# Graph network layers on one core: an early product in even groups, a bias as a product row, node adds inside the message loop

## What was changed

In the gated loop `mix_inputs` of an even group is issued ahead of the turn's `collect` instead of behind it; odd groups keep the order. In both layers the last bias becomes row 96 of the second weight matrix, against a row of ones in the hidden tile. In the message layer x + h is formed tile by tile inside the loop, in 25 adds of 125 x 96 in groups 25 to 49, and the closing section makes relu and residual in one operation that reads PSUM, in place of three. In the gated layer GpSimd's h + bias is gone, and the closing section adds the product to h in place.

```diff
@@ GateInputs
-        self.t = space[0:NP, 6272:6272 + NT * D].rearrange("p (t d) -> p t d", d=D)
-        self.uw2 = m.sb("uw2", [D, D], F32)
-        self.ub2 = m.sb("ub2", [NP, D], F32)
+        self.uw2 = m.sb("uw2", [D + 1, D], F32)
...
-                      (self.ub1[:, :], ub1.unsqueeze(1)), (self.uw2[:, :], uw2), (self.ub2[:, :], row(ub2, NP)),
+                      (self.ub1[:, :], ub1.unsqueeze(1)), (self.uw2[0:D, :], uw2), (self.uw2[D:D + 1, :], row(ub2, 1)),
@@ message_layer
-        w2_sb = m.sb("w2", [D, D], F32)
+        w2_sb = m.sb("w2", [D + 1, D], F32)
-        b2_sb = m.sb("b2", [NP, D], F32)
-        hid = both[0:D, :].rearrange("p (i w) -> p i w", i=2)
+        hid = both[0:D + 1, :].rearrange("p (i w) -> p i w", i=2)
...
-            sp.dma_start(b2_sb[:, :], b2.unsqueeze(0).to_broadcast([NP, D])).then_inc(loaded, 16)
+            sp.dma_start(w2_sb[D:D + 1, :], b2.unsqueeze(0)).then_inc(loaded, 16)
...
             for group in range(NG):
                 add_edges(group)
+                if group == JOIN:
+                    link(nc.vector.memset(hid[D:D + 1, :, :], 1.0))
+                if JOIN < group <= JOIN + NT:
+                    j = group - JOIN - 1
+                    nc.vector.tensor_tensor(x[:, j, :], x[:, j, :], h[:, j, :], ALU.add)
                 steps = make_onehots(group)
...
                 got = sums[0:NP, 4 + q % 2, 0:n * 128].rearrange("p (n w) -> p n w", w=128)[:, :, 0:D]
-                nc.vector.tensor_tensor(v, got, b2_sb[:, :].unsqueeze(1).to_broadcast([NP, n, D]),
-                                        ALU.add).then_inc(mixed_out, 1)
+                nc.vector.scalar_tensor_tensor(out=to, in0=got, scalar=0.0, in1=to,
+                                               op0=ALU.max, op1=ALU.add).then_inc(mixed_out, 1)
                 dve.wait_ge(mixed_out, q + 1)
-                link(nc.vector.scalar_tensor_tensor(out=v, in0=v, scalar=0.0, in1=h[:, m0:m0 + n, :],
-                                                    op0=ALU.max, op1=ALU.add))
-                link(nc.vector.tensor_tensor(to, to, v, ALU.add))
@@ gated_layer
-        hid = m.sb("hid", [D, 2, 4 * NP], F32)
+        hid = m.sb("hid", [D + 1, 2, 4 * NP], F32)
...
-            pool.wait_ge(gathered, NG)
-            nc.gpsimd.tensor_tensor(t[:, :, :], h[:, :, :], ub2_sb[:, :].unsqueeze(1).to_broadcast(wide),
-                                    ALU.add).then_inc(biased, 1)
...
+            link(nc.vector.memset(hid[D:D + 1, :, :], 1.0))
             dve.sem_inc(bias_set, 1)
...
-            dve.wait_ge(biased, 2)
+            dve.wait_ge(biased, 1)
...
-                v, d, sq = (a[:, m0:m0 + n, :] for a in (t, h, square))
+                v, d, sq = (a[:, m0:m0 + n, :] for a in (h, h, square))
...
             for turn in range(NG + 2):
                 if turn + 1 < NG:
                     mix_edges(turn + 1)
+                if turn + 1 < NG and turn % 2:
+                    mix_inputs(turn + 1)
                 if (turn + 3) // 2 < NG // 2:
                     collect((turn + 3) // 2, (turn + 1) % 2)
-                if turn + 1 < NG:
+                if turn + 1 < NG and turn % 2 == 0:
                     mix_inputs(turn + 1)
```

More of the change, by code:

```diff
@@ L47 @@
 WB = 4
+JOIN = 24
 WG = 12
@@ L1009, in _ @@
             sp.dma_start(w1_sb[:, :], w1).then_inc(loaded, 16)
-            sp.dma_start(w2_sb[:, :], w2).then_inc(loaded, 16)
+            sp.dma_start(w2_sb[0:D, :], w2).then_inc(loaded, 16)
             sp.dma_start(b1_sb[:, :], b1.unsqueeze(1)).then_inc(loaded, 16)
-            sp.dma_start(b2_sb[:, :], b2.unsqueeze(0).to_broadcast([NP, D])).then_inc(loaded, 16)
+            sp.dma_start(w2_sb[D:D + 1, :], b2.unsqueeze(0)).then_inc(loaded, 16)
             for group in range(NG):
@@ L1097, in hide @@
                     act.wait_ge(mixed, q - 1)
-                nc.scalar.activation(hid[:, q % 2, 0:n * NP], sums[0:D, 2 + q % 2, 0:n * NP], ACT.Relu,
+                nc.scalar.activation(hid[0:D, q % 2, 0:n * NP], sums[0:D, 2 + q % 2, 0:n * NP], ACT.Relu,
                                      bias=b1_sb[:, 0:1]).then_inc(hidden_out, 1)
@@ L1344, in gated_layer @@
         gw2_sb, gb2_sb, mw2_sb, uh, ua, ub1_sb = pre.gw2, pre.gb2, pre.mw2, pre.uh, pre.ua, pre.ub1
-        uw2_sb, ub2_sb, scale_sb, shift_sb = pre.uw2, pre.ub2, pre.scale, pre.shift
+        uw2_sb, scale_sb, shift_sb = pre.uw2, pre.scale, pre.shift
         table, first_stored = pre.table, pre.first_stored
         parts, middle, node_no, pick = pre.parts, pre.middle, pre.node_no, pre.gate_pick
-        gated, t, w1 = pre.gated, pre.t, pre.w1
+        gated, w1 = pre.gated, pre.w1
         rows = m.sb("rows", [EP, RING, GT - 1, 2 * D], F32)
@@ L1533, in _ @@
                     act.wait_ge(mixed, q - 1)
-                nc.scalar.activation(hid[:, q % 2, 0:n * NP], sums[0:D, q % 2, 0:n * NP], ACT.Gelu,
+                nc.scalar.activation(hid[0:D, q % 2, 0:n * NP], sums[0:D, q % 2, 0:n * NP], ACT.Gelu,
                                      bias=ub1_sb[:, 0:1]).then_inc(hidden_out, 1)
```

## The computation

```python
# message layer (96 edge features)
msg = relu(h[src] + edge_attr_96)
h2 = h + segment_sum(msg, dst)
h2 = relu(h2 @ W1 + b1) @ W2 + b2
x = x + (h + relu(h2))

# gated layer (32 edge features), h = relu(layernorm(x))
edge_input = concatenate([h[src], edge_attr_32])
messages = gelu(edge_input @ mW1 + mb1) @ mW2 + mb2
gates = sigmoid(gelu(edge_input @ gW1 + gb1) @ gW2 + gb2)
aggregated = segment_sum(messages * gates, dst)
update = gelu(concatenate([h, aggregated]) @ uW1 + ub1) @ uW2 + ub2
x = x + layernorm(h + update) * ln_g + ln_b
```

## Baseline

| what | value |
|---|---|
| measured | 3148.47 us (3145.11 to 3148.95) |
| profiled execution: time, span | 3141.55 us, 3139.6 us |
| busy of the span: PE, DVE, ACT, POOL | 86%, 73%, 21%, 37% |
| message loop, 1700 to 1900 us: PE, DVE, POOL busy | 190.58, 178.77 (523 instructions), 151.51 us of 200 |
| gated loop, 2260 to 3050 us: PE, DVE, ACT, POOL busy | 718.72, 654.85, 226.68, 593.70 us of 790 |
| mean granted clock: all, message loop, gated loop | 0.938, 1.00, 0.95 |

### One profiled run, no edit

The page is one execution under the profiler, slowest core; times in us unless marked ns, Lnnn a source line. Parts: engine busy times, 40 slices in busy tenths (PEclk is TensorE's granted clock), DMA queues, the critical chain, the costliest instruction groups (busy, mean ns, idle before and its releaser), DMA issues. The chain is left out here.

```text
span 3139.6 us, 72107 instructions
## 1 busy us (share of the span) xinstructions
PE 2702.6 (86%) x25058; PEld 2212.9 (70%) x25059; DVE 2279.9 (73%) x5907; ACT 670.7 (21%) x1329; POOL 1152.3 (37%) x1205
## 2 busy tenths in 40 slices
PE   4677777989999997996999999998699899889895
PEld 1222222689999997995999999997477767667773
DVE  7988877862332347347898889986588888887886
ACT  0011222410000005011222222221132222222221
POOL 0000000000000000002777777773477777777751
PEclk9999999899999998997999999997699999999996
DMA  1000000000000000002444444441344334334320
GB/s 31 0 0 0 0 0 0 2 2 2 1 2 2 1 2 5 2 1 67 126 126 122 117 124 126 120 123 30 95 108 112 106 106 114 107 106 112 109 81 16
DMA packets 105033, 180.74 MB, mean 58 GB/s; under 512 B 36226, under 2 KB 63780, under 8 KB 104747
## 3 DMA queue, kind: packets, MB, share of 16 engines
q0 software_dynamic: 47824, 89.19, 11.9%
q1 hardware_dynamic: 56923, 87.59, 9.3%
HBM read 171.88 MB, written 4.80 MB: 56 GB/s over the span
## 5 line engine op out<-in xcount | busy, mean ns | idle before, releaser
L1451 POOL DMA_INDIRECT gate_rows<-first_rows,all_src_i x637 | 616.2, 967 | 198.3 <-issue 191.6
L1051 POOL DMA_INDIRECT msg_rows<-h_rows,all_src_i x539 | 514.0, 954 | 164.1 <-issue 163.8
L608 PE MATMUL hop_sums<-dense_work,dense_counts 125*128 125x192 f16 (+1 forms) x6250 | 533.8, 248 | 20.2 <-DVE dense_work L572 8.2
L1260 PE MATMUL msg_sums<-pre_parts,pre_space 125*128 125x192 f16 x6125 | 524.6, 247 | 29.5 <-DVE pre_space L1133 29.4
L608 PEld LDWEIGHTS hop_sums<-dense_work,dense_counts 125*128 125x128 f16 x6250 | 530.2, 99 | 23.7 <-DVE dense_work L572 10.0
L1038 POOL MEMSET pre_middle<- 125x1 f32 x1 | 0.1, 98 | 1463.2 <-POOLq L680 1463.2
L1260 PEld LDWEIGHTS msg_sums<-pre_parts,pre_space 125*128 125x128 f16 x6125 | 506.3, 98 | 36.3 <-DVE pre_space L1133 31.6
L1700 PE MATMUL gate_sums<-pre_space,pre_parts 125*96 125x384 f16 x2450 | 446.7, 342 | 9.7 <-DVE pre_parts L1563 9.7
L442 PE MATMUL cnt_sums<-cnt_hot,cnt_near 128*128 x1000 | 341.8, 411 | 104.8 <-DVE cnt_hot L374 103.8
L1133 DVE TENSOR_SCALAR pre_space<-msg_src_near,pre_node_no 125x640 f16<-125x640 f16 x1225 | 395.5, 395 | 17.0 <-ACT msg_src_near L1063 16.8
L1700 PEld LDWEIGHTS gate_sums<-pre_space,pre_parts 125*96 125x96 f16 x2450 | 308.5, 129 | 137.2 <-issue 33.7
(11 more groups left out here) (286 smaller groups left out, 3297.7 us busy)
## 6 DMA issues: line engine op xcount, KB each, us to landing
msg_edge<-edges SPq DMA_DIRECT2D x98, 384.0 KB
msg_src_row<-src_rows SPq DMA_DIRECT2D x49, 312.5 KB
gate_edge<-edges SPq DMA_DIRECT2D x98, 128.0 KB
gate_rows<-first_rows,all_src_i POOLq DMA_INDIRECT x637
gate_src_row<-on_src SPq DMA_DIRECT2D x24, 375.0 KB
msg_rows<-h_rows,all_src_i POOLq DMA_INDIRECT x539
gate_inputs<-on_edges SPq DMA_DIRECT2D x49, 48.0 KB, 1.9
first_rows<-pre_space SPq DMA_DIRECT2D x6, 375.0 KB
```

The costliest lines, as they stand in the source:

```text
L608: last = nc.tensor.matmul(sums[:, g0 + i, 0:wide], counts[0:NP, at:at + 128], half[frm][:, k, 0:wide], start=(k == 0), stop=(k == NT - 1))
L1051: nc.gpsimd.indirect_dma_start(out=rows[:, r, k, :], out_offset=None, in_=table, in_offset=bass.IndirectOffsetOnAxis(ap=src_i[:, at:at + 1 ...
L1260: last = nc.tensor.matmul(got[group % 2][:, n, 0:2 * D], pick[:, c % 2, j, i * EP:(i + 1) * EP], parts[:, j, :], start=(j == 0), stop=(j = ...
L1451: nc.gpsimd.indirect_dma_start(out=rows[:, r, k, :], out_offset=None, in_=table, in_offset=bass.IndirectOffsetOnAxis(ap=src_i[:, at:at + 1 ...
```

## Forecast, written ahead of the run

The prediction took GpSimd's back-to-back gathers as the cap on the gated loop's gain. From 3148.5 us it took 25 for the gated loop and 1 net for the message stage: 3122 us, range 3110 to 3138.

## Timing with the edit

The kernel now needs 1.2% less time.

The changed kernel takes 3108.01 us (median of 4 runs, 3105.14 to 3110.46) against 3146.79 us for the kernel before, measured beside it: ratio 0.9877, 95% interval 0.9860 to 0.9894, or 38.8 us less.

What follows compares the result with a forecast made beforehand.

Steps and rivals of the forecast that it cites:

- the main gain: Gated loop: the even groups' product ahead of collecting removes VectorE's 72.1 us wait; 45 to 70 by waits, counted as 25.
- its cap: Gated loop: GpSimd issues gathers back to back, so only the 33 us lag after its last gather can shrink; 25 to 29 go.
- the shorter closing section: Message stage: two VectorE operations per batch go, 3.6 + 3.6 us and their gaps, about 7.5 us less.
- the charge of 5 to 7 us for 25 adds: Message loop: 25 adds of 96 columns, 7.3 us with gaps, charged 5 to 7 us as VectorE has no real slack.
- the lag that stays: End of the gated loop: 4 to 8 us left for landing and the last tiles, out of 33 us.
- The way it might have ended slower: Gated loop: TensorE waits for ScalarE, lag stays, message loop's adds cost 7 us; about 3156 us, slower given 0.03.
- The bias as a row of the product: Both layers: last bias as a row of the second weight matrix, claimed to cost nothing measurable.

## Review

### Why the forecast's gain was too small

The forecast gave 3122 us, range 3110 to 3138; measured were 3108.01 us, 38.8 us less than before (3146.79 measured beside it). The direction held, and so did the mechanism of the main gain, its cap and the shorter closing section. The step that failed is the charge of 5 to 7 us for 25 adds put into the message loop: they cost nothing measurable. It is the largest part of the miss; the next is the main gain, counted as 25 us, which was 29.5.

**The main cause, shown.** In the gated loop of the kernel before, VectorE's add of the seventh tile's product waited behind 26 collecting matmuls of TensorE in every second even group, 23 waits of 3.1 us, 72.1 us in all. Making this product ahead of collecting, alone and on the kernel before, took 30.6 us off (ratio 0.9901, 0.9886 to 0.9916). The changed kernel with the old order put back kept only 6.8 us of its gain. The two add up to 37.4 us of the 38.8, within the intervals.

**The cap by the gathers: right, and its size a little off.** The forecast said that the 72 us could not all be had, because GpSimd issues its 637 gathers back to back and only the lag behind its last gather, 33 us, could shrink. It left 4 to 8 us of lag and counted 25 us. Measured: the gathers took 809.0 us before and 808.2 us after, the lag fell to 3.5 us, so 29.5 us went. The mis-sized part is the lag that stays: for 2.18 of these 3.5 us VectorE had nothing to do but wait for the last rows to land. That the gathers bound the changed kernel and did not bind the kernel before was tested with 84 of them left out: the changed kernel then took 3062.41 us, 46 to 48 us less, and the kernel before 3145.39 us, no difference (ratio 1.0001, 0.9991 to 1.0010). The groups took 8.51 us before and 8.22 us after; with fewer gathers in the changed kernel 7.71 us, the pace of TensorE and VectorE when no add waits for rows.

The Trainium skill, page Perfetto Trace Analysis, section What "DMA-bound" means, counts as one kind of DMA bound an issuing engine whose track is solid with DMA slices. Taken as a test, it would call both kernels bound so, since GpSimd's track is equally full in both: issues of 0.95 us with 0.30 us between them in which it waits for nothing, and only 2.1 and 1.8 us of waiting for a buffer in 790. The runs agree for the changed kernel and not for the kernel before: there the gathers ran 11 to 34 us ahead of their use and 84 fewer of them changed nothing.

**The closing section of the message layer: right.** Two of three VectorE operations per batch went, forecast 7.5 us. From the last sum of the loop to the first gather of the next layer it was 68.9 us before and 60.9 after, 8.1 us less; over all profiled executions, 68.9 to 69.2 with the three operations and 60.5 to 61.3 with one.

**The adds inside the message loop: the step that failed.** The forecast charged 5 to 7 us for 25 adds of 0.25 us and a gap each, because VectorE had 178.8 us busy of 200 and "the rest mostly gaps between 523 instructions". It took these gaps for time that another instruction would have to add to. Measured alone the adds cost nothing (ratio 0.9998, 0.9989 to 1.0008; 5 us would be 1.0016), and the 25 groups that hold them took 173.54 us, against 173.61 to 173.77 us in the three kernels without them (172.50 to 174.52 us in the three that hold the other edits too). Most of their 6.1 us is found again on VectorE: the idle time ahead of the sum that follows them fell from 9.9 to 5.4 us over groups 24 to 49. The profile had put that idle time down to "issue", that is, to nothing it can see; the add ran in it. A part of each add also runs under the instruction ahead of it (it starts at 1691.53 us, and that instruction ends at 1691.60). TensorE was the fuller engine there (170.6 of 179 us, against VectorE's 160.2) and waited no longer for VectorE with the adds than without (8.2 and 8.4 us). That TensorE sets the pace of that loop fits these numbers but was not tested.

**The range.** The low end, 3110 us, already assumed nearly the whole lag and the whole closing section, and lies 38.5 us below the 3148.47 that the forecast started from. The measured difference is 38.8 us, about the same, but the kernel before took 3146.79 us in the measurement beside it, 1.7 us less than the number that the forecast started from. The middle was off by 14 us and the end of the range by 2, and of both 1.7 us is that difference: that the time fell just outside the range, and not on its end, is chance. With 29.5 in place of 25, 8.1 in place of 7.5 and 0 in place of 5 to 7, the forecast sum would have given 3148.5 - 37.6 = 3110.9 us, or 3113 with the 2 us of the memset (below). The rest down to 3108.0 is the 1.7 us and one to two microseconds that no experiment explains.

**The way it might have ended slower** did not come: that the early product would make TensorE wait for ScalarE to release the bank or to copy the collected rows. From 2260 to 3050 us of the changed kernel TensorE waited 0.2 us for the bank and not at all for the copy.

**The bias as a row of the product** was forecast to cost nothing measurable. Its one memset of 0.89 us in the message loop cost about 2 us where it stands: the group that holds it took 7.50 to 7.57 us in the three kernels with the memset and 5.44 to 5.68 us in the four without. It was not run alone; whether the rest of the loop makes up for these 2 us is not shown. From first to last edge add the loop took 665.0, 664.7, 665.7 and 663.6 us without the memset and 664.8, 667.1 and 667.0 us with it.

### What to carry to other kernels

When engines share a loop and each waits for the others' results, look at what each of them waits for in the middle of its turn: a small product that another engine needs should be issued ahead of a long batch that nobody waits for yet. Before pricing such a gain by the waits that it removes, find the engine that has no waits at all, and take its distance ahead of its users as the most that can be won (here the 33.0 us from last gather to last use, of which 29.5 were won). After that the gathers themselves have to become fewer; 84 of 637 left out gave another 46 to 48 us. Idle time marked "issue" ahead of an instruction may take up a short independent one, so such a gap is not proof that an added instruction costs its full time. A longer one, or one whose end the engine is made to wait for, may cost more than its time: the memset at the same place was both. Where a few microseconds decide, run it alone.

### What the runs showed of the hardware that was not expected

- An added independent VectorE operation of 125 x 96 floats, 0.244 us long, lengthened a loop in which VectorE was about 90% busy by nothing measurable in 25 uses (ratio 0.9998, 0.9989 to 1.0008). The idle time behind it shrank by 0.18 us a use (9.9 to 5.4 us over 25). At the same place a memset of 0.89 us, whose end the kernel makes VectorE wait for, made its group about 2 us longer (7.50 to 7.57 us against 5.44 to 5.68).
- The gathers' pace on GpSimd hardly depends on what the other engines do: 637 of them took 808.2 to 810.6 us in all five kernels that have all of them, 1.27 us each, whether VectorE was busy 615.4 or 645.3 us of the stretch from 2260 to 3000 us.
- Taking 84 gathers (13%) away without touching another engine's work made the changed kernel 46 to 48 us faster and the kernel before not at all.
